# A gated attention block with eight experts: zero rows in front of the expert regions, a join of centred rows, packed biases and new orders at the ends

## The chip, the cores and the metric

The kernel runs on one core of a Trainium2 chip, as one launch. The metric is the device time in microseconds. The kernel before was timed three times: 1199.0 us is the median, 1198.6 the lowest and 1204.22 the highest. One more execution was profiled, and all rows below are from that one: it took 1203.51 us, of which 1201.8 lie between the first and the last instruction.

## The reference, cut to what matters

There are 32 items of 112 rows with 256 columns (x), each with a context of 375 rows. The gates g are single numbers, `_ln` normalises a row to mean 0 and variance 1 with eps = 1e-5, and all is in float32.

```
x   = x + tanh(g_xattn) * cross_attention(layernorm(x), ctx)         # 16 heads of 16
src = layernorm(x)
r   = _ln(src + self_attention(src)) * ln1_g + ln1_b
gates = softmax(r @ gW + gb);  the two largest of 8 keep their score
moe = sum over the two experts e of  score_e * (relu(r @ W1[e] + b1[e]) @ W2[e] + b2[e])
x   = x + tanh(g_ffn) * (_ln(r + moe) * ln2_g + ln2_b)
```

## The kernel before

The program has three stages with a hole between the first two. Each engine (TensorE = PE, VectorE = DVE, ScalarE = ACT, GpSimd = POOL, and SP, which issues loads) has its own instruction stream; they wait for each other by semaphores.

**Attention (0 to about 875 us).** An item passes through some 40 steps, named by a stage letter: N loads and normalises x; A projects keys, values and queries for the cross attention; M finds the maxima of its scores; B does scores, exponentials and weighted values; F makes the first residual sum (x1); C, X and D are the same for the self attention; E makes the expert input, ranks the rows and sends them. The order in which the steps of different items follow each other is written out by hand in three lists: `FIRST` (the start), `ORDER` (a turn that is repeated 14 times, for the middle items) and `LAST` (the end). Every engine walks the same list and does its own part of each step. SP's loads go by the list too: x and the context of an item at `N.load`, the residual at `F.load`, the store of x1 plus a shift at `F.shift`. All weights and biases are loaded behind the first two `N.load`s (`load_weights`, L584): nine biases as columns of 128 partitions in pieces of 4 bytes, six as rows copied to all partitions, the rest singly.

In `E.rank` VectorE gives each row its place in the region of its two experts; a region is a range of rows of the DRAM buffer `sent`. In `E.send` GpSimd scatters the rows there with two indirect DMAs (L735). Each row of 258 numbers carries the score and the row of `kept` to which its result goes back. The last tile of an expert is not full: it reads past the rows that were sent. So that it finds zeros there, SP writes zeros behind the rows of each region: eight DMAs of 352 rows (L576), once the rows of item 29 are ranked, and GpSimd's sends of items 30 and 31 wait for them (`tails_zeroed`, L733). xm, the row buffer, has two slots: item 31's xm waits for the sends of item 29 (L1168).

**The plan.** After the last `E.rank` VectorE works out from the counts which expert and which first row each of the 63 tiles has (L1182 to L1211), TensorE turns the two columns into a row, and VectorE writes them as the integer `table` (L1213). SP waits for all sends and stores (`attention_over`, L632), then for the table, then reads a register from it, then issues the first tile load (L641).

**Experts (about 900 to 1144 us).** 63 tiles of 128 rows. Per tile TensorE transposes the rows (L1485), makes the hidden layer (L1495) and the output (L1507); ScalarE copies the rows and the expert's first weights (L895, L897); VectorE adds the hidden bias with a relu in four parts (L1226), then works out the rows to scatter to (a row whose `back` is 0 was a zero row and goes to a spill area, L1240 to L1244), adds the output bias and scales by the score and adds r (L1246, L1249); GpSimd scatters the tile to `kept` (L749).

**Join (1146 us to the end).** 28 tiles of 128 rows, in a pipeline over four PSUM banks. SP loads the two results of each row (256 KB), TensorE adds them in PSUM by two products with the identity, VectorE does statistics of the row (L1262, L1273), adds eps (L1275), subtracts the mean and scales (L1266), GpSimd raises the variance to the power -1/2 (L760), VectorE multiplies by it and adds the shifted x1 (L1281), and ScalarE's queue stores 128 KB (L910). The first eight tiles are written out, the others run in a loop of four.

Of the kernel before, what the change touches and what calls it, by code (L numbers as in the profile page):

```python
# [48 lines left out]
LAST_KNOWN = NB - 3  # L49
BEHIND = (NB - 1 - LAST_KNOWN) * T + P  # L50
NT = NB * T * TOP // P + E - 1

# [5 lines left out]
def index_of(step):  # L58
    return int(step[len(kind_of(step)):] or 0)
# [64 lines left out]
class Turn:  # L124
# [40 lines left out]
    def before(self, pool, step):  # L165
# [3 lines left out]
        if i < 0:  # L169
# [13 lines left out]
    "F.oN", "C.yT"]  # L183

FIRST = """
    S.set A.k0 A.k1 N.load N.load A.xT N.ln A.k0 A.q S.mask A.v0 N.ln A.xT M.max0 A.q M.max1 A.k1 M.max2 A.v1 M.max3
    A.v0 M.max0 M.mT A.k0 M.max1 W.gate0 N.ln N.ln B.s0 A.k1 A.v1 B.s1 A.xT A.v0 M.max2 B.pv0 M.max3 A.xT A.q B.s2
    A.k0 W.fold M.max0 M.mT N.load A.q M.max1 B.pv1 B.pv2 B.s0 F.oN A.k1 M.max2 F.aT A.v1 M.max3 W.gate1 B.s1 M.mT
    A.v0 N.ln B.s2 W.gate2 A.v1 M.max0 A.xT F.out M.max1 B.pv0 B.pv1 N.load F.res B.pv2 B.s0 F.oN A.k0 M.max2 F.res
    A.k1 B.s1 F.load N.load N.load F.norm C.yT A.v0 M.max3 F.aT N.ln C.qk0 C.qk1 B.s2 M.mT A.q F.out X.max F.norm  # L190
    B.pv0 B.pv1 F.load F.load F.load B.pv2 F.shift M.max0 A.k0 B.s0 F.oN C.v A.xT C.yT M.max1 F.aT A.v1 M.max2 X.mT
    N.ln C.v N.load N.load B.s1 C.qk0 C.qk1 D.s A.k1 F.load A.q C.bias X.max A.v0 F.shift M.max3 A.xT F.out C.bias
    B.s2 M.mT A.q A.k0 M.max0 B.pv0 D.pv M.max1 F.res F.res F.norm E.oN F.load A.v1 B.s0 B.pv1 F.shift B.pv2 C.yT B.s1
    N.load F.oN A.k1 B.s2 X.mT C.bias C.qk0 C.qk1 N.ln M.max2 B.pv0 B.pv1 M.max3 F.aT C.v D.s M.mT A.v0 N.load X.max
    A.xT F.out F.load B.s0 F.shift X.mT A.q A.v1 M.max0 F.res F.res D.pv F.norm B.pv2 D.s F.oN N.ln F.load C.yT A.k0
    N.load M.max1 F.aT A.k1 M.max2 E.aT F.out B.s1 F.shift E.oN F.load E.out C.qk0 C.qk1 F.norm M.max3 B.pv0 B.pv1
    B.s2 E.norm M.mT A.v0 E.gate M.max0 A.xT A.v1 X.max B.pv2 D.pv E.pick F.res B.s0 E.rank X.mT A.q C.bias C.v D.s
    N.ln F.oN C.yT A.k0 N.load M.max1 F.aT A.k1 M.max2 E.copy E.aT F.out B.s1 F.shift E.oN F.load E.out C.qk0 C.qk1
    F.norm M.max3 B.pv0 B.pv1 B.s2 E.norm M.mT A.v0 E.gate M.max0 A.xT A.v1 X.max B.pv2 D.pv E.pick F.res B.s0 E.rank
    X.mT A.q C.bias C.v D.s N.ln F.oN C.yT""".split()  # L200

LAST = """
    E.send E.copy E.send A.k0 M.max1 E.oN E.aT A.k1 M.max2 F.aT C.qk0 B.s1 A.xT F.out C.qk1 M.max3 E.aT E.out B.s2
    F.norm A.v0 M.max0 M.mT A.v1 A.q M.max1 B.pv0 B.pv1 X.max D.pv B.pv2 M.max2 F.oN A.k0 M.max3 C.yT C.v B.s0 F.aT
# [36 lines left out]
     "half": (2, {"M.max", "X.max"})}, BEGIN, END, FIRST, LAST, "SW")  # L241

# [1314 lines left out]
```

## Time and profile before

| what | value |
|---|---|
| median of three runs | 1199.0 us |
| profiled execution, its span | 1203.51 us, 1201.8 us |
| TensorE busy | 1113.0 us (93% of the span) |
| VectorE busy | 828.3 us (69%) |
| ScalarE busy | 687.3 us (57%) |
| GpSimd busy | 268.6 us (22%) |
| moved by DMA | 79.18 MB, mean 66 GB/s |

The shares are averages over stages with different limits; what sets the time in one stretch is read from that stretch. The times in rows are microseconds from the first instruction. L735 is line 735 of the kernel before. In a timeline row stand the start, the duration, the engine, the line, the operation, the output and the inputs, and in brackets how long the engine was idle just before and what ended that. "issue" is time in which the engine waited for nothing that the profile shows. SPq and ACTq are the issuing of DMAs. PEclk is the granted clock of TensorE as a share of 2.4 GHz. Names ending in digits have lost them (x1 reads as x).

### The profile page before, as it was taken

The page shows a single profiled execution, that of the slowest core. Times are in us where ns is not written, and L with a number is a line of the kernel's source. Part 1 is how long each engine was busy: PE and PEld are TensorE (multiplying, and loading weights), DVE is VectorE, ACT ScalarE, POOL GpSimd, SP SyncE. Part 2 cuts the span into 40 slices and gives each one's busy share as a digit, 9 for nine tenths or more (in the row PEclk, how much of TensorE's full clock was granted, in tenths as well). Part 3 has the DMA queues.
Part 4 walks back from the last instruction along what each step waited for, and adds up shares of the span by engine and source line. Part 5 has one row for each costly group of instructions (what it writes and reads, how often), then busy time and mean ns, then how long its engine had stood idle before and what let it go on. Part 6 is the DMA issues. An engine that isn't in the chain of part 4 may idle for free.

```text
span 1201.8 us, 36411 instructions
## 1 busy us (share of the span) xinstructions
PE 1113.0 (93%) x12924; PEld 836.2 (70%) x12925; DVE 828.3 (69%) x2431; ACT 687.3 (57%) x1186; POOL 268.6 (22%) x371
## 2 busy tenths in 40 slices
PE   7999999999999999999999999998609999999964
PEld 4676667777677776676677766666408999999942
DVE  6656577777777777776768686876714666666667
ACT  4667767777777777777676767666303333333200
POOL 1011112112222112222112221222311222222233
PEclk9999999999999999999999999999758999999988
DMA  6102412231111111111101110011146222222174
GB/s 151 39 26 62 121 58 76 69 97 57 42 41 35 34 51 37 38 42 42 34 19 50 49 34 26 29 33 56 44 100 182 78 72 70 70 70 70 53 217 159
DMA packets 66598, 79.18 MB, mean 66 GB/s; under 512 B 14009, under 2 KB 52537, under 8 KB 66329
## 3 DMA queue, kind: packets, MB, share of 16 engines
q1 hardware_dynamic: 52680, 54.24, 16.4%
q0 software_dynamic: 6096, 15.66, 3.9%
q10 hardware_dynamic: 7680, 7.34, 1.9%
q8 instruction: 95, 1.56, 0.5%
q14 instruction: 47, 0.38, 0.1%
HBM read 51.32 MB, written 25.90 MB: 64 GB/s over the span
## 4 chain that ended last, share of the span: by engine, by line
PE 83%; issue 6%; DVE 4%; DMA 3%; ACT 1%; POOL 1%; another core or an unknown queue 1%; SPq 0%; DVEq 0%; ACTq 0%; POOLq 0%
PE bank L1299 13%; PE quad L1309 11%; PE bank L1495 10%; PE quad L1507 9%; PE quad L1321 8%; PE bank L1399 6%; PE sums L1332 6%; PE bank L1446 4%; PE quad L1318 3%; PE bank L1292 3%; PE bank L1435 3%; PE bank L1467 2%; PE bank L1332 2%; PE bank L1416 1%; ACT probs L787 1%
## 5 line engine op out<-in xcount | busy, mean ns | idle before, releaser
L787 ACT ACTIVATE probs<-quad 125x1792 f32<-125x1792 f32 (+1 forms) x128 | 213.2, 1665 | 107.7 <-PE quad L1321 105.8
L1047 DVE TENSOR_REDUCE row_max_A<-quad 112x2 f32<-112x750 f32 x128 | 120.3, 940 | 86.7 <-PE quad L1309 82.4
L865 ACT ACTIVATE scored_half<-quad 112x750 bf16<-112x750 f32 (+1 forms) x160 | 131.7, 823 | 55.4 <-PE quad L1309 48.6
L1495 PE MATMUL bank<-tile_inT,tile_w 128*128 128x128 f32 x1008 | 125.4, 278 | 0.4 <-ACT tile_w L897 0.4
L1049 DVE TENSOR_REDUCE row_max_A<-scored_half 112x2 f32<-112x750 bf16 x128 | 118.9, 929 | 3.8 <-ACT scored_half L865 3.4
L1226 DVE TENSOR_SCALAR hiddenT<-bank,hidden_b 128x128 f32<-128x128 f32 x252 | 70.9, 344 | 72.3 <-PE bank L1495 71.9
L1495 PEld LDWEIGHTS bank<-tile_inT,tile_w 128*128 128x128 f32 x1008 | 120.1, 195 | 0.8 <-ACT tile_w L897 0.8
L1507 PE MATMUL quad<-output_w,hiddenT 128*128 x504 | 119.1, 380 | 0.0
L1309 PE MATMUL quad<-kT_A,qT_A 32*112 32x375 f32 x1024 | 115.3, 519 | 1.0 <-ACT probs L787 0.7
L1299 PE MATMUL bank<-ctxT,wxk 128*128 128x375 f32 x256 | 95.5, 497 | 7.7 <-DMA bxk<-in_bxk_dram 6.0
L749 POOL DMA_INDIRECT kept_dram<-tile_out,take_back x63 | 60.5, 961 | 187.5 <-DVE tile_out L1249 180.9
L694 POOL TENSOR_TENSOR inv_std_N<-moments_N,minus_half 112x1 f32<-112x1 f32 x32 | 17.6, 551 | 375.8 <-DVE moments_N L955 375.8
L1507 PEld LDWEIGHTS quad<-output_w,hiddenT 128*128 128x128 f32 x504 | 90.9, 190 | 10.0 <-issue 0.2
L1399 PE MATMUL bank<-wxv,ctxT 128*125 128x256 f32 x384 | 96.0, 387 | 0.0
L1332 PE MATMUL sums<-probs,values_A 125*32 125x112 f32 x3072 | 88.8, 261 | 3.4 <-issue 3.4
L1332 PEld LDWEIGHTS sums<-probs,values_A 125*32 125x32 f32 x3072 | 72.4, 110 | 25.1 <-issue 22.6
L1321 PE MATMUL quad<-qT_A,kT_A 32*125 32x224 f32 x1536 | 89.4, 349 | 0.0
L735 POOL DMA_INDIRECT sent_dram<-xm,send_row x64 | 62.9, 983 | 76.6 <-issue 31.8
L1399 PEld LDWEIGHTS bank<-wxv,ctxT 128*125 128x125 f32 x384 | 69.6, 194 | 10.2 <-issue 1.9
L1321 PEld LDWEIGHTS quad<-qT_A,kT_A 32*125 32x125 f32 x1536 | 73.2, 183 | 0.0
L895 ACT ACTIVATE tile_inT<-bank 128x256 f32<-128x256 f32 x32 | 12.3, 384 | 103.0 <-PE bank L1485 103.0
L1309 PEld LDWEIGHTS quad<-kT_A,qT_A 32*112 32x112 f32 x1024 | 36.9, 169 | 43.4 <-ACT probs L787 20.1
(225 smaller groups left out, 2057.7 us busy)
## 6 DMA issues: line engine op xcount, KB each, us to landing
ctxT<-in_ctxT_dram SPq DMA_DIRECT2D x32, 375.0 KB, 3.4
tile_in<-sent_dram SPq DMA_DIRECT2D x63, 129.0 KB
join_in<-kept_dram SPq DMA_DIRECT2D x28, 256.0 KB, 3.4
hidden_w<-in_hidden_w_dram SPq DMA_DIRECT2D x8, 512.0 KB, 4.6
output_w<-in_output_w_dram SPq DMA_DIRECT2D x8, 512.0 KB, 5.9
x_in<-in_x_dram SPq DMA_DIRECT2D x32, 112.0 KB, 2.3
x_res<-in_x_dram SPq DMA_DIRECT2D x32, 112.0 KB, 2.0
kept_dram<-x_shift SPq DMA_DIRECT2D x32, 112.0 KB, 3.7
```

The costliest lines, as they stand in the source:

```text
L787: act.activation(probs[0:rows, t.buffer("probs", step), :, :], quad[0:rows, :, 0:U * T], ACT.Exp, scale=SCALE).then_inc(taken[kind_of(step ...
L865: act.activation(scored_half[:, t.buffer("half", step), 0:RT // 2 * n].rearrange("t (r s) -> t r s", s=n), quad[0:T, RT // 2:RT, 0:n], ACT ...
L1047: dve.tensor_reduce(row_max["A"][:, i:P // 2:ROWS], quad[0:T, 0:RT // 2, 0:S], AX_X, ALU.max).then_inc(taken[kind], 1)
L1049: dve.tensor_reduce(row_max["A"][:, P // 2 + i:P:ROWS], scored_half[:, t.buffer("half", step), 0:RT // 2 * S].rearrange("t (r s) -> t r s" ...
L1226: ins = dve.tensor_scalar(hiddenT[:, k, f, :], hidden_bank[k][:, f * P:(f + 1) * P], hidden_b[:, f, bass.ds(e, 1)], 0.0, ALU.add, ALU.max)
L1299: mm = pe.matmul(out, w[:, c, m * P:(m + 1) * P], actT[:, c, :], start=c == 0, stop=c == DC - 1)
L1309: mm = pe.matmul(quad[0:T, i, at:at + n], qT[a][rows, k, c, e, :], kT[a][rows, k, c, :], start=True, stop=True)
L1321: mm = pe.matmul(quad[0:n, i, c * RH * T:(c + 1) * RH * T], kT[a][rows, k, c, j * n:(j + 1) * n], qT[a][rows, k, c, :, :].rearrange("p e t ...
L1332: mm = pe.matmul(out[h * VW:(h + 1) * VW, g * T:(g + 1) * T], values[a][0:n, k, j, g * G + h, :], probs[0:n, b, i, (c * RH + e) * T:(c * R ...
L1399: mm = pe.matmul(bank[0:SC, (j - first) * D:(j - first + 1) * D], ctxT[:, k, c, j * SC:(j + 1) * SC], wxv[:, c, :], start=c == 0, stop=c = ...
L1495: mm = pe.matmul(hidden_bank[k][:, f * P:(f + 1) * P], tile_w[:, k, c, f * P:(f + 1) * P], tile_inT[:, k, c, :], start=c == 0, stop=c == D ...
L1507: mm = pe.matmul(output_bank[k][:, 0:D], hiddenT[:, k, f, :], output_w[:, f, bass.ds(e * D, D)], start=f == 0, stop=f == FC - 1)
```

## The change

Six things are changed together.

- **Zero rows in front.** Each region begins with 128 zero rows, written behind the load of item 5 (`margins_zeroed`), and rows are placed from the 129th on. An expert's last tile now reaches back: it starts so that it ends with the expert's last row, and does some rows of the tile before it again, or reads the zeros in front. Which rows of a tile are new is known per tile from the plan (`row_is_new`); the others go to the spill area (`spill_to`). The loads of zeros behind the regions and both waits on them go.
- **The plan** gets four more instructions on VectorE ahead of the table and three behind it, with one more product on TensorE between them. SP reads the first tile's row ahead of its wait for the sends.
- **Centred rows.** In the expert stage VectorE takes the row's sum with the last operation of a tile, and writes 256 times the row less that sum. The join then needs no mean: ScalarE squares the sum of the two rows and adds up (one more PSUM column holds eps), GpSimd takes the power, VectorE scales and adds.
- **Packed biases.** The host lays nine bias columns, the gates and the gate's weights side by side (`columns`, 44 numbers for each partition) and six vectors behind each other (`rows`); each is one load.
- **Each load a step.** The weight loads (`L.K`, `L.Q`, ...) and the context load (`N.ctx`) have places of their own in the lists.
- **The lists** `FIRST` and `LAST` are ordered anew. They hold the same TensorE steps, as often as before. `ORDER` is the same but for `N.ctx`.

```diff
 # E.rank, E.send, SP
-        elif step == "E.rank" and t.item("E") == LAST_KNOWN:
-            sp.wait_ge(rows_zeroed, 5)
-            sp.wait_ge(rows_known, 1)
-            for e in range(E):
-                row_no = sp.value_load(next_i[0:1, e:e + 1], ...)
-                sp.dma_start(io["sent"][bass.ds(row_no, BEHIND), :]..., zero_row...).then_inc(tails_zeroed, DMA)
+    if n == 5:                                   # behind N.load of item 5
+        sp.wait_ge(rows_zeroed, 5)
+        for e in range(E):
+            sp.dma_start(io["sent"][e * REGION:e * REGION + P, :]..., zero_row...).then_inc(margins_zeroed, DMA)
-            if t.item("E") > LAST_KNOWN:
-                pool.wait_ge(tails_zeroed, E * DMA)
 # SP ahead of the experts
-    attention_over(sp)
+    sp.wait_ge(margins_zeroed, E * DMA)
     sp.wait_ge(table_ready, 1)
...
         first = sp.value_load(table[0:1, bass.ds(n + NT, 1)], ...)
+        if t.base == 0:
+            attention_over(sp)
 # the plan, VectorE
-    dve.tensor_tensor(tile_rest, tile_count, counts[:, 0:1], ALU.add)
+    dve.scalar_tensor_tensor(tile_rest, tile_count, float(-P), counts[:, 0:1], ALU.add, ALU.add)
     step(14)
+    dve.tensor_scalar(tile_want, tile_row, float(P), None, ALU.mult)
     dve.scalar_tensor_tensor(tile_row, tile_row, float(P), tile_rest, ALU.mult, ALU.min)
+    step(16)
+    dve.tensor_tensor(tile_twice, tile_want, tile_row, ALU.subtract)
+    step(17)
     dve.scalar_tensor_tensor(tile_row, tile_expert, float(REGION), tile_row, ALU.mult, ALU.add)
+    step(18)
+    dve.tensor_scalar(tile_row, tile_row, float(P), None, ALU.add)
     dve.wait_ge(table_turned, 1)
     dve.tensor_copy(table, rows_bank[0][0:1, 0:2 * NT]).then_inc(table_ready, 1)
+    dve.tensor_scalar(twice_diag, ident[:, 0:NT], tile_twice, float(P), ALU.mult, ALU.min).then_inc(twice_known, 1)
+    dve.wait_ge(twice_spread, 1)                 # PE: ones x twice_diag into rows_bank[1]
+    dve.tensor_scalar(row_is_new, rows_bank[1][:, 0:NT], tile_f, None, ALU.is_le).then_inc(spill_known, 1)
+    dve.scalar_tensor_tensor(spill_to, row_is_new, 1.0, spill_rows, ALU.is_lt, ALU.mult).then_inc(spill_known, 1)
 # TensorE, ahead of the second tile's transposition
+    if t.base == 1:
+        pe.wait_ge(spill_known, 1)
 # a tile, VectorE
-    dve.tensor_scalar(is_spill, meta[:, 1:2], 0.0, spill_row, ALU.is_equal, ALU.mult)
-    dve.wait_ge(spill_steps, ...)
-    dve.tensor_scalar(spill_row, spill_row, float(P), None, ALU.add)
-    dve.scalar_tensor_tensor(take_back, meta[:, 1:2], -1.0, is_spill, ALU.add, ALU.add)
+    dve.scalar_tensor_tensor(take_back, meta[:, 1:2], row_is_new[:, bass.ds(n, 1)], spill_to[:, bass.ds(n, 1)], ALU.mult, ALU.add)
     dve.tensor_tensor(tile_sum, output_bank[k][:, 0:D], output_b[:, bass.ds(e * D, D)], ALU.add)
-    dve.scalar_tensor_tensor(tile_out, tile_sum, meta[:, 0:1], tile, ALU.mult, ALU.add)
+    dve.scalar_tensor_tensor(tile_raw, tile_sum, meta[:, 0:1], tile, ALU.mult, ALU.add, accum_out=raw_sum)
+    dve.wait_ge(row_summed, ...)
+    dve.tensor_scalar(tile_out, tile_raw, float(D), raw_sum, ALU.mult, ALU.subtract)
 # the join
-    JOIN = Plan(JT, 8, JR, {"A": 0, "B": 1}, ["A.add", "B.norm"], {})
+    JOIN = Plan(JT, 8, JR, {"A": 0, "S": 2}, ["A.add", "S.store"], {})
+    act.wait_ge(join_added, ...)
+    act.activation(join_square, join_bank[k][:, 0:D + 1], ACT.Square, scale=D ** -0.5, accum_out=square_mean).then_inc(join_squared, 1)
+    act.wait_ge(result_made, ...)                # of two tiles back
     act.dma_start(io["out"][bass.ds(n * P, P), :], result[:, k, :])
+    pool.tensor_tensor(join_inv, square_mean, minus_half, ALU.pow).then_inc(join_inverted, 1)
-    dve: bn_stats, scalar_tensor_tensor (subtract the mean, scale), bn_aggr, tensor_scalar (eps), scalar_tensor_tensor (result)
+    dve.wait_ge(join_inverted, ...)
+    dve.scalar_tensor_tensor(join_gain, join_bank[k][:, 0:D], join_inv, ln2_gain, ALU.mult, ALU.mult).then_inc(join_scaled, 1)
+    dve.wait_ge(join_scaled, ...)
+    dve.tensor_tensor(result, join_gain, x1_in[...], ALU.add).then_inc(result_made, 1)
 # biases
-    column(bxk, io["bxk"]) ...                   # nine of these, six row(...), gates, gate_b, gate_w
+    sp.dma_start(columns[:, :], io["columns"][:, :]).then_inc(w_loaded["K"], DMA)
+    sp.dma_start(rows..., io["rows"].partition_broadcast(P)).then_inc(w_loaded["R"], DMA)
 # the end of the lists: TensorE's last steps
-    ... F.out X.max D.pv E.aT E.oN X.mT E.out C.v E.aT C.yT D.s E.out C.qk0 C.qk1 C.v E.rank X.max D.pv E.oN X.mT E.aT D.s E.out D.pv E.rank E.oN E.aT E.out E.rank E.rank
+    ... F.out X.max D.pv E.aT C.v E.oN E.out C.yT X.mT C.qk0 C.qk1 E.aT D.s C.v E.rank E.out X.max D.pv E.oN X.mT E.aT D.s E.out D.pv E.oN E.rank E.aT E.out E.rank E.rank
 # around the last item's values, where SP loads the output biases
-    ... B.s2 E.rank B.pv0 B.pv1 X.max B.pv2 E.aT D.s X.mT F.oN ...
+    ... B.s2 E.rank C.v E.out C.yT X.max B.pv0 B.pv1 B.pv2 D.s F.oN X.mT ...
 # the beginning: A.k0 is the context's key projection, A.v its values
-    ... A.v1 M.max3 A.v0 M.max0 M.mT A.k0 ...
+    ... A.v1 A.v0 M.max3 A.v1 A.xT M.max0 M.mT A.k0 ...
```

## Rows read from the trace of the kernel before

**Rows 1.** Stretches: length, busy us of each engine, granted clock, DMA share, GB/s.
```profile
780.00:870.00 90.00, 76.39 (x1092) 56.57 (x1089) 66.92 (x239) 50.90 (x100) 26.27 (x34) 0.92 0.14 43
822.00:826.00 4.00, 2.35 (x31) 0.89 (x31) 0.03 (x1) 0.00 (x0) 2.88 (x4) 1.00 0.83 302
870.00:900.00 30.00, 0.62 (x4) 0.28 (x4) 5.93 (x41) 0.89 (x4) 4.55 (x5) 0.50 0.50 102
960.00:990.00 30.00, 30.00 (x210) 27.94 (x210) 19.58 (x75) 10.64 (x16) 7.81 (x9) 1.00 0.23 70
1155.00:1160.00 5.00, 4.22 (x17) 2.71 (x16) 4.90 (x18) 0.00 (x0) 2.91 (x4) 1.00 0.94 288
1180.00:1190.00 10.00, 6.78 (x24) 4.06 (x24) 8.93 (x31) 0.00 (x0) 4.25 (x6) 1.00 0.62 202
```

**Rows 2.** Timeline of the end of attention, the plan and the first tile.
```profile
820.16 0.36 SPq L568 DMA_DIRECT2D output_b<-in_output_b_dram  x1
...
864.85 21.96 SPq L576 DMA_DIRECT2D sent_dram<-zero_row  x8
...
865.92 0.94 POOL L735 DMA_INDIRECT sent_dram<-xm,send_row  x1 [0.30 <-DVE xm L1170]
...
872.30 0.48 DVE L1170 SCALAR_TENSOR_TENSOR xm<-r_gain,inv_std_E,ln_b 112x256 f32<-112x256 f32 x1 [1.42 <-DMA sent_dram<-xm,send_row]
...
875.37 0.17 DVE L1118 CAST send_row<-route 112x2 uint32<-112x2 f32 x1
...
877.55 0.16 DVE L1207 SCALAR_TENSOR_TENSOR tile_row<-tile_row,tile_rest 128x1 f32<-128x1 f32 x1
877.75 0.16 DVE L1210 SCALAR_TENSOR_TENSOR tile_row<-tile_expert,tile_row 128x1 f32<-128x1 f32 x1
...
878.36 0.28 DVE L1213 CAST table<-bank 1x126 int32<-1x126 f32 x1 [0.46 <-PE bank L1474]
891.71 0.98 POOL L735 DMA_INDIRECT sent_dram<-xm,send_row  x1 [21.86 <-DMA sent_dram<-zero_row]
893.00 0.94 POOL L735 DMA_INDIRECT sent_dram<-xm,send_row  x1 [0.30 <-issue]
...
904.12 3.78 PE L1495 MATMUL bank<-tile_inT,tile_w 128*128 128x128 f32 x16 [0.36 <-ACT tile_w L897]
```

**Rows 3.** Chain of waits between the last send and the first tile: start, us, what.
```profile
896.12 2.60 DMA sent_dram<-xm,send_row
...
899.76 2.14 DMA tile_in<-sent_dram
```

**Rows 4.** Timeline of one expert tile late in the stage.
```profile
1132.90 1.95 PE L1495 MATMUL bank<-tile_inT,tile_w 128*128 128x128 f32 x16
1132.98 0.21 DVE L1240 TENSOR_SCALAR is_spill<-tile_in,spill_row 128x1 f32<-128x1 f32 x1 [0.59 <-PE quad L1507]
...
1135.01 1.12 DVE L1226 TENSOR_SCALAR hiddenT<-bank,hidden_b 128x128 f32<-128x128 f32 x4 [0.70 <-PE bank L1495]
```

**Rows 5.** Timeline: ScalarE's sum and copy, and join results (first two, last).
```profile
835.95 0.19 ACT L854 ACTIVATION_READ_ACCUMULATOR gate_exp<-logits,minus_max 112x1 f32 x1
...
902.74 0.38 ACT L895 ACTIVATE tile_inT<-bank 128x256 f32<-128x256 f32 x1 [28.51 <-PE bank L1485]
...
1153.51 0.48 DVE L1281 SCALAR_TENSOR_TENSOR result<-join_gain,join_inv,x_in 128x256 f32<-128x256 f32 x1
...
1154.92 0.48 DVE L1281 SCALAR_TENSOR_TENSOR result<-join_gain,join_inv,x_in 128x256 f32<-128x256 f32 x1
...
1196.59 0.48 DVE L1281 SCALAR_TENSOR_TENSOR result<-join_gain,join_inv,x_in 128x256 f32<-128x256 f32 x1
```

**Rows 6.** The line of the stores: ns min/median/max, first and last start.
```profile
L910 ACTq DMA_DIRECT2D out_dram<-result x28: 338/344/378, 1154.0 to 1197.1; - x28
```

**Rows 7.** Timeline of TensorE's two waits for loads at the start.
```profile
6.00 5.34 PE L1299 MATMUL bank<-ctxT,wxk 128*128 128x375 f32 x8 [6.00 <-DMA bxk<-in_bxk_dram]
...
27.82 1.50 PE L1299 MATMUL bank<-ctxT,wxk 128*128 128x375 f32 x4 [1.70 <-DMA ctxT<-in_ctxT_dram]
```

More of the change, by code:

```diff
@@ L178 @@
 ORDER = [
[4 rows of a table removed]
-    "F.oN", "C.yT"]
-FIRST = """
[L186 to L200, printed above, removed]
@@ L240 @@
      "probs": (PROBS, {"B.s", "D.s"}),
-     "half": (2, {"M.max", "X.max"})}, BEGIN, END, FIRST, LAST, "SW")
+     "half": (2, {"M.max", "X.max"})}, BEGIN, END, FIRST, LAST, "SWL")
 TR = 6
@@ L555, in move @@
                         sp.dma_start(x_in[:, k, :], io["x"][bass.ds(n * T, T), :]).then_inc(x_loaded[k], DMA)
+                    elif step == "N.ctx":
+                        n, k = t.item("N"), t.slot("N")
                         if t.later("N", 2):
@@ L582, in move, with load_weights @@
                         sp.dma_start(kept_rows(n, AT_X1), x1_shift[:, k, :]).then_inc(x1_stored[k], DMA)
-            def load_weights(stage):
-                if stage == "K":
+            def load_weights(group):
+                if group == "K":
                     square(wxk, io["wxk"]).then_inc(w_loaded["K"], DMA)
-                    column(bxk, io["bxk"]).then_inc(w_loaded["K"], DMA)
-                if stage == "Q":
+                    sp.dma_start(columns[:, :], io["columns"][:, :]).then_inc(w_loaded["K"], DMA)
+                elif group == "Q":
@@ L589, in load_weights @@
                     square(wxq, io["wxq"]).then_inc(w_loaded["Q"], DMA)
-                    column(bxq, io["bxq"]).then_inc(w_loaded["Q"], DMA)
-                if stage == "V":
+                elif group == "V":
                     square(wxv, io["wxv"]).then_inc(w_loaded["V"], DMA)
-                if stage == "B":
+                elif group == "B":
                     square(wxo, io["wxo"]).then_inc(w_loaded["B"], DMA)
-                    column(bxv, io["bxv"]).then_inc(w_loaded["B"], DMA)
-                    row(bxo, io["bxo"]).then_inc(w_loaded["B"], DMA)
-                    sp.dma_start(gates[:, 0:1], io["g_xattn"].partition_broadcast(P)).then_inc(w_loaded["B"], DMA)
-                    sp.dma_start(gates[:, 1:2], io["g_ffn"].partition_broadcast(P)).then_inc(w_loaded["B"], DMA)
@@ L614, in turn @@
                     return
-                for stage in ("KQV", "BC")[n] if n < 2 else ():
-                    load_weights(stage)
+                if n == 5:
+                    sp.wait_ge(rows_zeroed, 5)
+                    for e in range(E):
+                        sp.dma_start(io["sent"][e * REGION:e * REGION + P, :].rearrange("p (h d) -> p h d", h=2),
+                                     zero_row[:, :].unsqueeze(1).to_broadcast([P, 2, SENT // 2])).then_inc(margins_zeroed, DMA)
                 if n == 6:
@@ L1276, in join_turn @@
[L1276 to L1282 removed]
+                        dve.wait_ge(result_made, t.item("A", 1, -1))
@@ L1471, in _ @@
             ATTENTION.run(pe, turn)
-            pe.wait_ge(plan_steps, 16)
+            pe.wait_ge(plan_steps, 19)
             pe.transpose(rows_bank[0][0:1, 0:NT], tile_expert[0:NT, :], ident[0:NT, 0:NT])
             pe.transpose(rows_bank[0][0:1, NT:2 * NT], tile_row[0:NT, :], ident[0:NT, 0:NT]).then_inc(table_turned, 1)
+            pe.wait_ge(twice_known, 1)
+            pe.matmul(rows_bank[1][:, 0:NT], ones[0:NT, :], twice_diag[0:NT, :], start=True, stop=True).then_inc(twice_spread, 1)
             pe.wait_ge(moe_loaded, 2 * E * DMA)
```

287 lines of the change are left out of this document (151 added, 136 removed), and 8 rows, old and new, of the table ORDER.

## The prediction

> **What bounds the kernel now.** I read the table of stretches first. TensorE is busy in 30.00 of 30 us in the middle of the expert stage [rows 1], and the page's slices show the same for most of the attention stage: there TensorE sets the pace and only its own work counts. Two places are different. From 870 to 900 us TensorE works 0.62 us, at a granted clock of 0.50, the lower of its two levels (1.2 GHz). In the join, from 1180 to 1190 us, VectorE is the busiest with 8.93 of 10 us, and the DMA engines stand at 0.62 [rows 1].
>
> The timeline says what fills the hole at 870. SP issues eight DMAs that write zeros behind the rows of the eight regions; they start at 864.85 and take 21.96 us. GpSimd's second-last pair of sends waits 21.86 us for them, until 891.71 [rows 2]. The chain of waits goes on from there: the last send is counted from 896.12 for 2.60 us, then SP reads the first tile's row from the table (898.72 to 899.76, 1.04), then the first tile load goes out [rows 3]. The table for this read had been there since 878.64 [rows 2]. So 24 us lie between the last send row (875.54) and the first tile load, while three short things are owed: two pairs of sends, a table, a register load.
>
> **The change part by part.** The sum is made against the profiled execution: 1203.5 us, its span of 1201.8 and 1.7 around it. The three timed runs have their median at 1199.0, 4.5 lower; I take the differences over to that.
>
> *The hole.* The zero rows now stand in front of each region and are written behind the load of item 5, some 800 us earlier. With that GpSimd's wait goes. A second wait goes too: the last item's xm stands 1.42 us behind the landing of the pair that GpSimd ended at 865.92; that landed only at 872.3, beside the zeros. At 2.60 us, as the undisturbed last send [rows 3], it would have landed at 868.5, before xm is wanted at 870.88 [rows 2]. So the last send row comes at 875.54 - 1.42 = 874.12. From there: its first send at about 874.3, the second 1.29 later (as 891.71 to 893.00), landed 2.60 after its start: 878.19. The pair before it has its rows one item earlier and is out by then. The plan gets two more dependent steps of 0.20 (as 877.55 to 877.75) and one independent of 0.07: the table is ready at 878.64 - 1.42 + 0.47 = 877.69. SP's read of it now stands ahead of its wait for the sends, 1.04 as before: 878.73. That is later than the sends, so the **table and its read are late next**, and the first tile load goes out at 878.75 instead of 899.76: **-21.0**. TensorE's new wait (spill_known) is for three small VectorE and TensorE instructions behind the table, under 1 us, done before the first tile lands, 2.14 after its issue [rows 3]; queued behind that wait stands the second tile's transposition. Bounds: if 4 us of another wait is found there, -17. If TensorE, idle some 8 us instead of 28, starts its first tile at the higher clock (3.78 now [rows 2], 1.95 later [rows 4]) and half as much is won on the second, another 2.5: -23.5. I take nothing from the clock, since TensorE is thinly used before the hole too (76.39 of 90 us at 0.92 [rows 1]).
>
> *The join.* VectorE has five operations per tile; from the first result at 1153.51 to the last at 1196.59, 27 steps take 1.596 us each [rows 5]. Now it has two, the scaling out of PSUM and behind it an addition, each 0.48 at most (the result's operation [rows 5]): 0.95. The squares go to ScalarE: 0.38 for 256 columns out of PSUM, 0.19 to read a sum [rows 5], 0.34 for the store that it issues [rows 6], with its waits about 1.1. Behind ScalarE's new wait for a result of two tiles back stands the next tile's square, for which GpSimd's power and VectorE wait; at 1.1 per tile that result is there by then. What is next is the transfer: a tile moves 256 KB in and 128 KB out, 393 thousand bytes. From 1155 to 1160 the DMA engines stand at 0.94 with 288 GB/s, so at some 306 full [rows 1]: 1.285 us per tile at the very best, 1.365 at 288. I take 1.36: 27 x (1.596 - 1.36) = **-6.4**. The ends: at 1.60 nothing is gained, at the engines' 1.1 it is 13.4. Fill and drain I leave: the first result comes one chain of square, power, scaling and addition after the first load, as now after statistics and power, and the last store follows its result.
>
> The Trainium skill's page "DMA: Bandwidth & Descriptors" (Specifications) puts HBM's limit for one core at about 358 GB/s, which as an estimate carries a tile in 1.10 us; by that page the join gains 13.4 and the time is 7 us lower. The row at 1155 does not bear it out for this mix: 0.94 busy at 288.
>
> *The expert tiles.* Per tile VectorE loses two one-column operations and the wait between them, about 0.3 from 1132.98 on, and gets a 256-column scaling (0.48 at most), the read of a row sum (0.1) and a wait. The second part, which ends 0.70 ahead of the next activation at 1135.01, grows by some 0.3. VectorE waits 0.59 and 0.70 for TensorE in each tile of 3.73 us [rows 4]: hidden in 62 tiles, and at the last one nothing hides it: **+0.3**. If that cover were gone, each 0.1 us would cost 6.3 in 63 tiles. Behind the new wait for the sum stand only the scaling and the next activation, which waits for TensorE anyway. Without zero rows behind them the tiles reach back and do some rows twice; their number (63) and size stay, and so does the count of scattered rows.
>
> *The start.* Nineteen small loads (single biases in 4-byte pieces, rows, gates) become two. The first matmul waits until 6.00 for such a load of biases; its successor is third in the queue instead of fourth and has 176 bytes in a row: up to 1 us. The matmul at 27.82 waits 1.70 for a context [rows 7]; in the new order one more value step and two transpositions stand in front of it, and the queue ahead of the context is shorter: most of the 1.7. Against that the mask step stands ahead of the first normalisation on VectorE, about 0.5. **-2**, between -3.5 and +2. The eight margin loads (1.06 MB, some 4 us of SP's queue) hold up a residual load that the order puts over 10 us of TensorE work ahead of its use: nothing.
>
> *The end of attention.* The new order holds the same TensorE steps; its last 14, from the last item's self-attention maxima on, stand as they did but for two neighbours that change places. So the tail is as long as before, and what stands ahead of it can change: TensorE is idle 13.6 of the 90 us from 780 [rows 1]. One stall is plain. The 1 MB load of output biases is issued at 820.16 [rows 2], and from 822 to 826 the values' small matmuls come in handfuls, 2.35 of 4 us busy, with nothing that they wait for in the profile and the DMA engines at 0.83 [rows 1]. The new order puts three other steps between that load and those matmuls. I take the idle time of these 4 us, 1.65, and as much again from the rest: **-3**. No row prices a new order: its ends are -11, most of the idle time, and +8, as the loss of more than half as much again.
>
> Sum: -21.0 - 6.4 + 0.3 - 2 - 3 = -32.1. So 1171.4 for the profiled execution, and 1199.0 - 32.1 = **1167** for the median.
>
> **The rivals.** *The join at the engines' pace*, 1.1: -13.4 instead of -6.4, 1160. For it: the DMA engines' share falls to 0.62 where VectorE sets the pace, and 0.94 may be queueing in the first tiles. Against it: the rate beside that share, 288.
> *The join stays*: the store now waits on ScalarE behind a square, and the tiles of the loop (1.6 on average) are already slower than the first ones written out (1.41 from 1153.51 to 1154.92 [rows 5]), so the loop's own waits may set 1.6. Then 1173.
> *The order gives*, -11 instead of -3: 1159. *The order takes or the hole keeps a wait*: +8 at the end of attention, or half of the 21 us stays because the plan or another transfer takes the zeros' place, and the change does not do what it says: 1178.
> *Slower than before*: VectorE becomes the bound of the expert tiles. It decides from 3.73 us of VectorE time per tile; now it has 2.44 (3.73 less the two waits), with the change some 2.75. To end above 1199 a tile has to take 3.73 + 32/63 = 4.24, which asks 1.8 us of an operation whose nearest rows have 0.48; at 4.35 the time is 1206. For it speaks only that no row shows a sum beside a full-width result.
>
> **How the numbers follow.** Chances: forecast 0.46, join fast 0.14, join stays 0.12, order gives 0.10, order takes or hole stays 0.12, VectorE bound or worse 0.06. The forecast's own range is 1161 to 1172. The range for 8 in 10 adds the hole's ends, the join's and part of the order's: 1151 to 1182. About 0.5%, 6 us, is what a measurement of this kernel can tell from no change. All cases but the last lie below 1193: faster 0.92, same 0.04, slower 0.04.
>
> **What would show it.** The first tile load goes out some 4 to 5 us after the last send row, and GpSimd's sends have no long wait ahead of them. Join results lie 1.36 us apart with the DMA engines over 0.9; at 1.1 it is the first rival, at 1.6 the second. Expert tiles still lie 3.73 apart, with VectorE waiting for TensorE. The first wait for a context is gone. It is wrong if the tiles' distance has grown, if the last send row lies later than 875.5, or if a wait over 4 us stands between the plan and the first tile.

## The result, and the profile after

The changed kernel takes 1166.09 us (median of 9 runs, 1164.56 to 1172.08) against 1201.24 for the kernel before (10 runs, 1198.60 to 1205.63): ratio 0.9713, with an interval of 0.9694 to 0.9733. The forecast was 1167, in a range of 1151 to 1182. The profiled execution of the changed kernel took 1164.09 (span 1162.3), 2.0 under its median; that of before, 1203.5, lies 2.3 over its own. So the two traces differ by 39.4 us where the medians differ by 35.2, and some of what is read from one pair of traces is chance; the experiments tell which.

The span in five pieces, cut at the last cast of the send row, the first tile load, the first and the last result [rows 2, 3, 5]:

| piece | before | after | difference | forecast |
|---|---|---|---|---|
| start to last send row | 875.37 | 865.60 | -9.8 | -6.4 |
| last send row to first tile load | 24.4 | 5.1 | -19.3 | -19.6 |
| first tile load to first result | 253.8 | 252.8 | -1.0 | +0.3 |
| first to last result | 43.1 | 34.2 | -8.9 | -6.4 |
| last result to end | 5.2 | 4.6 | -0.6 | 0 |
| span | 1201.8 | 1162.3 | -39.5 | -32.1 |

The stretches of the changed kernel (length, busy us of each engine, granted clock, DMA share, GB/s) that answer to [rows 1]:

```profile
780.00:860.00 80.00, 69.01 (x1059) 51.69 (x1057) 61.94 (x219) 46.94 (x93) 24.88 (x32) 0.97 0.13 38
860.00:880.00 20.00, 7.25 (x38) 6.01 (x39) 9.46 (x58) 4.68 (x10) 4.67 (x6) 0.53 0.25 70
960.00:990.00 30.00, 30.00 (x210) 27.96 (x209) 20.44 (x75) 10.64 (x16) 7.97 (x9) 1.00 0.23 70
1125.00:1130.00 5.00, 4.38 (x20) 3.21 (x18) 3.85 (x10) 2.32 (x10) 2.62 (x5) 1.00 0.90 281
1130.00:1140.00 10.00, 8.40 (x34) 5.59 (x33) 6.70 (x16) 3.81 (x16) 4.82 (x9) 1.00 0.98 319
```

In the stretch with the hole TensorE now works 7.25 of 20 us, where it worked 0.62 of 30; it still fills the expert tiles (30.00 of 30); in the join VectorE no longer sets the pace (6.70 of 10) and the DMA engines have risen to 0.98.

The timeline of the hole, which answers to [rows 2]:

```profile
865.60 0.17 DVE L1115 CAST send_row<-route 112x2 uint32<-112x2 f32 x1
866.58 0.94 POOL L725 DMA_INDIRECT sent_dram<-xm,send_row  x1 [1.63 <-issue]
867.83 0.95 POOL L725 DMA_INDIRECT sent_dram<-xm,send_row  x1 [0.30 <-issue]
869.06 0.28 DVE L1213 CAST table<-bank 1x126 int32<-1x126 f32 x1 [0.46 <-issue]
874.95 3.78 PE L1494 MATMUL bank<-tile_inT,tile_w 128*128 128x128 f32 x16
```

and the chain of waits through it, which answers to [rows 3]:

```profile
867.83 2.59 DMA sent_dram<-xm,send_row
870.73 2.02 DMA tile_in<-sent_dram
```

The 21.86 us of waiting are gone. The table is there at 869.34, and with 1.04 for its read it would let the load go at 870.4; the last send lands at 867.83 + 2.59 = 870.42. The two are late together, and the load goes out at 870.73. The plan got three more instructions ahead of the table, not four as the list of changes says: from the send row to the table pass 3.46 us, 0.47 more than before (2.99). The first tile's matmuls still take 3.78 us, at a granted clock of 0.50, the lower of the two levels.

### The profile page after: what moved, and what is told of

Its sections match the earlier page's. It is cut to its first block and busy times, and to the rows that moved or that the text cites. A ratio compares the mean times of both kernels' runs of the same rounds, so it can differ in the third digit from the quotient of the medians.

```text
span 1162.3 us, 36170 instructions
## 1 busy us (share of the span) xinstructions
PE 1107.7 (95%) x12925; PEld 833.6 (72%) x12926; DVE 821.2 (71%) x2355; ACT 702.1 (60%) x1242; POOL 268.0 (23%) x372
## 5 line engine op out<-in xcount | busy, mean ns | idle before, releaser
L1327 PE MATMUL sums<-probs,values_A 125*32 125x112 f32 x3072 | 86.2, 261 | 0.6 <-issue 0.6
L886 ACT ACTIVATE tile_w<-hidden_w 128x1024 f32 x63 | 66.1, 1049 | 0.0
```

The costliest lines, as they stand in the source:

```text
L1327: mm = pe.matmul(out[h * VW:(h + 1) * VW, g * T:(g + 1) * T], values[a][0:n, k, j, g * G + h, :], probs[0:n, b, i, (c * RH + e) * T:(c * R ...
```

## The experiments

Each kernel was profiled once, and timed beside the kernel before on the same chip.

**The hole alone.** The kernel before with this part of the change only:

```
-    elif step == "E.rank" and t.item("E") == LAST_KNOWN:
-        ... eight loads of a row number, eight DMAs of zeros behind the regions
+    if n == 5:
+        ... eight DMAs of zeros in front of the regions
-    first = sp.value_load(table ...)        # behind the wait for the sends
+    first = sp.value_load(table ...)
+    if t.base == 0: attention_over(sp)
-    is_spill, spill_row, take_back           # three operations per tile
+    take_back = meta * row_is_new + spill_to
```

> The kernel before with the zero rows in front and the tiles that reach back, alone: old orders, old loads, old join. Compared row by row, the two traces give the hole 19.2 us (from the last send row to the first tile load 24.2 before, 5.0 after) and 1.4 for the wait of the last xm. Theory (the parts add): the time falls by 20.6, to 1180 or 1181, and the first tile load goes out some 5 us behind the last send row. Rival (the new order of the last steps shortens the hole, and with the old one another wait fills half of it): 1190 or more, with a wait over 4 us between the last send row and the first tile load.

Measured: 1181.87, ratio 0.9849 (0.9828 to 0.9870), so 18.1 us. Its timeline:

```profile
877.35 0.17 DVE L1114 CAST send_row<-route 112x2 uint32<-112x2 f32 x1
878.35 0.95 POOL L732 DMA_INDIRECT sent_dram<-xm,send_row  x1 [1.75 <-issue]
879.60 0.94 POOL L732 DMA_INDIRECT sent_dram<-xm,send_row  x1 [0.30 <-issue]
880.82 0.28 DVE L1212 CAST table<-bank 1x126 int32<-1x126 f32 x1 [0.46 <-issue]
882.53 4.85 SPq L639 DMA_DIRECT2D tile_in<-sent_dram  x5
```

From send row to load 5.2 us, with the old order of the last items: the zero rows made the hole, not the order. The time lacks 2.5 us against the theory's 20.6; its interval, 15.6 to 20.6 us, just reaches that. Its profile is of the slowest of the four runs (1186.08), and it loses 3.3 us at the start: the transposition of item 10's maxima starts at 265.6 us (262.3 in before). For 1.4 of them the trace has a reason. SP issues the early zero writes (68.3 to 74.2) ahead of a residual load; GpSimd waits for that load until 79.60, where it had it at 69.85 in before, and TensorE stands idle behind it:

```profile
79.60 0.72 POOL L707 TENSOR_TENSOR x_res<-x_res,bxo 112x256 f32<-112x256 f32 x1 [14.92 <-DMA x_res<-in_x_dram]
81.43 0.38 PE L1293 MATMUL bank<-ident,y 112*128 112x112 f32 x2 [1.43 <-DVE y L956]
```

Neither before nor after, nor the kernel after with the old order of the first items (below), has such a wait there.

**The join alone.** The kernel before with the centred rows and the new join:

```
-    scalar_tensor_tensor(tile_out, tile_sum, meta, tile, mult, add)
+    scalar_tensor_tensor(tile_raw, tile_sum, meta, tile, mult, add, accum_out=raw_sum)
+    tensor_scalar(tile_out, tile_raw, D, raw_sum, mult, subtract)
-    ... bn_stats, bn_aggr, + eps, power, scaling, result
+    ACT: Square with accum_out;  POOL: power;  DVE: scaling, addition
```

> The kernel before with the centred rows and the new join alone; the zero rows stay behind the regions. Theory (the parts add, and the DMA engines set the join's pace at some 320 GB/s): results 1.24 us apart, the time from the last tile's output to the end falls from 58.5 to 48.6, the whole by 9.5 to 10, to about 1191; the expert tiles stay 3.73 apart, since VectorE's extra scaling lies in its waits for TensorE. Rival (the scaling shows where the old spill operations stay on VectorE too): tiles 3.9 to 4.0 apart, 11 to 17 us given back, the time 1202 to 1208.

Measured: 1195.49, ratio 0.9963 (0.9946 to 0.9980), only 4.4 us; neither theory is whole. The results lie 1.370 us apart, not 1.24. And the tiles have slowed: from the first tile load to the last output 247.6 us pass, 243.5 in before and 243.0 in after, so 0.065 per tile more than before. The old spill operations and the new scaling together no longer fit under TensorE's work; the runs with copies below fit that.

**The two orders.** The kernel after with the old FIRST, and with the old LAST, each context load right behind its item's load and the weights' loads where they stood:

```
-    A.k0 N.ctx S.set S.mask A.k1 N.ln N.ln A.xT L.K A.k0 N.load A.q A.v0 ...
+    S.set A.k0 A.k1 N.load N.ctx L.K L.Q L.V N.load N.ctx L.B L.C0 L.C1 L.C2 L.C3 L.R A.xT ...
```

> The kernel after with the old order of the first ten items; the biases stay packed, each load stands right behind the load it stood behind before, all else as after. At the tenth item the new kernel is 5.4 us ahead in the traces; of that 1.1 is the shorter wait for the first load of biases. Theory (the order of the steps gives the rest, 4.3): 1170 to 1171. Rival (the packed loads, nineteen fewer in SP's queue, give it): 1166 to 1167, as after.

Measured: 1166.34, ratio 0.9726 (0.9701 to 0.9752): the rival. Item 10's transposition starts at 257.0 us, as in after (256.9). Its waits of TensorE in the first 200 us (in total, times, longest):

```profile
PE bank L1294 <- DMA columns<-in_columns_dram: 5.6, 1, 5.6
PE quad L1313 <- DVE row_max_A L1044: 0.6, 1, 0.6
PE quad L1313 <- DVE maxT_C L1063: 0.4, 1, 0.4
```

The wait of 1.7 for a context [rows 7] is gone with the old order too. With the packed loads it is gone in either order; the new order of the first items gives nothing that shows.

> The kernel after with the old order of the last items, each context load right behind its item's load; all else as after. From the middle of the attention stage to the last send row the new kernel gains 3.0 us beside the xm wait of 1.4. Theory (the order gives them): 1169 to 1170, with TensorE's matmuls of the values in handfuls behind the load of output biases again. Rival (the missing zero writes free SP and the DMA queues at the end, the order gives nothing): 1166 to 1167.

Measured: 1172.94, ratio 0.9786 (0.9767 to 0.9805), 6.6 over the kernel with the old first items on the same chip: the theory's side. In the profiles, from item 10's transposition to the last send row, the old last items take 610.9 us here and 611.8 in the hole alone; the new ones take 608.7 in after, and 608.3, 607.5, 610.9, 607.8 and 608.4 in the five other experiments that leave this stretch alone, 608.6 on average. So 2.7 us are seen there on average, though one of the new ones (610.9) is no faster than the old; the rest of the 6.6 the profiles don't show. The handfuls are back. TensorE's timeline of this kernel:

```profile
818.14 0.41 PE L1327 MATMUL sums<-probs,values_A 125*32 125x112 f32 x6 [0.33 <-issue]
818.87 0.40 PE L1327 MATMUL sums<-probs,values_A 125*32 125x112 f32 x5 [0.33 <-issue]
819.59 0.40 PE L1327 MATMUL sums<-probs,values_A 125*32 125x112 f32 x5 [0.31 <-issue]
```

**The load of output biases.** Whether that load makes the handfuls, as the forecast said, one more wait in the kernel before tells:

```
                         keys_over(sp)
+                        sp.wait_ge(made["C.qk"], NB * 2)
                         sp.dma_start(output_b ...)
```

> The kernel before with one more wait ahead of the 1 MB load of output biases: it goes out when the last queries and keys of the self-attention are made (about 845 us) instead of at 820. In the 8 us behind that load TensorE stands idle 2.93 us in the profile of before, 2.40 and 2.43 in the two kernels that keep its order, 2.34 with the old last items in the new kernel, and 0.00 to 0.39 where three other steps stand between the load and the values' small matmuls. Theory (the load delays them): the matmuls from 820 to 828 run without gaps, idle 1.0 us or less there, and a stall of its own size, or less, stands at the new place. Rival (the order of those steps alone, whatever the load does): idle 2.3 to 2.9 us in the same 8 us as before.

Measured: 1201.43 against 1202.56, no difference that a single run can tell. From 820 to 828 us TensorE stands idle 2.38 us, where it was 2.93 in before: the rival. The load's row, and TensorE's timeline:

```profile
L569 SPq DMA_DIRECT2D output_b<-in_output_b_dram x1: 361/361/361, 846.3 to 846.3; - x1
```
```profile
821.08 0.41 PE L1333 MATMUL sums<-probs,values_A 125*32 125x112 f32 x6 [0.34 <-issue]
821.86 0.39 PE L1333 MATMUL sums<-probs,values_A 125*32 125x112 f32 x4 [0.36 <-issue]
822.60 0.26 PE L1333 MATMUL sums<-probs,values_A 125*32 125x112 f32 x1 [0.35 <-issue]
```

The load is 26 us later, and the values' matmuls come in handfuls as before. So the load does not make them, and the forecast's cause falls. In after the same picture stands elsewhere, far from that load (first two rows), while at the place of the forecast all 96 matmuls of the values run through without a gap (third row):

```profile
565.55 0.42 PE L1327 MATMUL bank<-probs,values_C 112*32 112x112 f32 x4 [0.17 <-issue]
566.30 0.41 PE L1327 MATMUL bank<-probs,values_C 112*32 112x112 f32 x4 [0.33 <-issue]
817.12 2.51 PE L1327 MATMUL sums<-probs,values_A 125*32 125x112 f32 x96
```

Where the handfuls come, many small matmuls stand close together: at 565 the 32 of the self-attention's values behind 32 of the other, at 818 and 821 values behind values and self-attention maxima. But the 96 at 817.12, right behind the 32 of self-attention scores, stand as close and don't stall, so closeness alone isn't the cause either. The releaser is "issue", nothing that the profile shows; what makes the handfuls stays open.

**What bounds the join.** Eight load buffers instead of four, with twelve tiles written out instead of eight; and, apart from it, most stores left out, and with them the waits of results for a free result buffer:

```
-JOIN = Plan(JT, 8, JR, ...)
+JL = 8
+JOIN = Plan(JT, 12, JL, ...)
-    sp.wait_ge(join_added, t.item("A", 1, 1 - JR))
+    sp.wait_ge(join_added, t.item("A", 1, 1 - JL))
```
```
+    if not t.later("S", JR) or t.base >= JT:
         act.dma_start(io["out"] ...)
```

> The kernel after with eight buffers for the join's loads instead of four (the four result buffers and PSUM banks stay). In four profiles with the new join the results lie 1.27, 1.36, 1.37 and 1.38 us apart on average, 0.96 where no load is waited for. Theory (bytes: the DMA engines are full at some 320 GB/s, so 393 thousand bytes take 1.23): the distance becomes 1.23 to 1.25 in every execution, the loads begin without waiting for the first sums, and the time falls by 2 to 5 against after. Rival (the four loads in flight set the pace, each 3.5 to 3.8 us from issue to landing): with eight the distance falls to the engines' 0.96, and the time by 8 to 11.

> The kernel after with only the first four and the last two of the 28 stores of the join; so the output of the others is left out, and a tile moves 262 thousand bytes instead of 393. Theory (bytes): at 320 GB/s 0.82 us per tile, less than the engines' 0.96: the results come 0.95 to 1.05 us apart. Rival (four loads in flight): the distance stays at 1.25 to 1.38.

Measured: eight buffers 1163.64, ratio 0.9701 (0.9668 to 0.9735), not separable from after by its interval; the distance of the results is 1.211. Without the stores one run took 1165.1, and the distance is 1.185: below the rival's 1.25, above the theory's 1.05. A stretch of each, first with eight buffers, then without stores:

```profile
1134.00:1144.00 10.00, 8.07 (x32) 5.01 (x30) 6.29 (x16) 3.34 (x15) 4.58 (x8) 1.00 1.04 360
```
```profile
1134.00:1144.00 10.00, 8.68 (x38) 6.45 (x37) 6.96 (x17) 4.28 (x18) 4.65 (x9) 1.00 0.75 228
```

A third of the bytes less gives 0.08 us of 1.27, at a share of 0.75: so bytes alone don't bound it. From 1124 to 1144 us eight loads in flight move 344 GB/s at a share of 1.01, where four move 304 at 0.94, and 353 at 1.01 in their last 5 us: so 319 at a share of 0.98 was not full either.

What bounds it, the chain of waits shows (start, us, what). First after, then the kernel with eight buffers:

```profile
1126.84 3.52 DMA join_in<-kept_dram
1131.81 3.74 DMA join_in<-kept_dram
```
```profile
1125.62 3.95 DMA out_dram<-result
1130.14 4.66 DMA out_dram<-result
1135.34 4.20 DMA out_dram<-result
```

In after the chain goes from load to load, with a tile's sum between them: 4.97 us for the four tiles that share the four buffers, 1.24 per tile. That is a quarter of a buffer's round: the landing of its load (median 3.5 us in after) and what passes until the sum has freed it and the next load is issued, 4 x 1.267 - 3.5 = 1.6. Without stores the landing is 2.9, which with the same 1.6 makes 1.13; 1.185 is measured. With eight load buffers the loads are ahead (the last is issued at 1143.9), and the chain goes from store to store: there are still four result buffers, and a result waits until the store of four tiles back has landed. From the first of these stores to the third pass 9.72 us for eight tiles, 1.22 per tile; VectorE waits 6.1 us for them from 1125 to 1155, against 1.4 in after. From 1145.06 on the results come 0.96 to 1.16 apart but for one, the engines' own pace. So the theory has the size of what eight buffers give, but not by bytes; the rival is right about why four loads give 1.27, and missed that the four result buffers come next. More result buffers were not tried.

**The cover of the expert tiles.** Two and four more copies of a tile on VectorE, ahead of the addition of the output bias:

```
+        dve.wait_ge(spared, ...)    # copies of two tiles back
...
+    for i in range(2):          # 4 in the second kernel
+        dve.tensor_copy(spare[:, k, i, :], tile).then_inc(spared, 1)
     dve.tensor_tensor(tile_sum ...)
```

> The kernel after with two more copies of a tile (128x256, into memory that nothing reads) on VectorE in every expert tile, about 0.35 to 0.42 us each, so 0.7 to 0.84. VectorE waits 0.59 and 0.63 us for TensorE in a tile of 3.73 now. Theory (those waits are the cover): nothing or less than 0.05 us per tile, the stage from the first tile load to the last output at 243 to 246 us. Rival (the two waits don't add up, each covers only what stands in front of it): a third of the copies shows, 0.2 to 0.3 per tile, 256 to 262 us.

> The same with four copies, 1.4 to 1.7 us per tile: more than the two waits of 1.22 together. Theory: VectorE has become the bound, the tiles lie 3.9 to 4.2 apart, the stage takes 255 to 273 us and the waits of VectorE for TensorE are gone. Rival (VectorE's time per tile has room beyond those waits): 243 to 246 us.

Measured: from the first tile load to the last output 259.5 us with two copies and 284.6 with four, against 243.0 (times 1182.47 and 1209.75, one run each). With two that is the rival's; with four it is above the theory's 273, and the rival falls. The two rows each of VectorE that give the length of the copies, after, with two, with four:

```profile
1099.37 0.22 DVE L1246 SCALAR_TENSOR_TENSOR take_back<-tile_in,row_is_new,spill_to 128x1 uint32<-128x1 f32 x1 [0.59 <-PE quad L1506]
1099.50 0.42 DVE L1248 TENSOR_TENSOR tile_sum<-quad,output_b 128x256 f32<-128x256 f32 x1
```
```profile
1103.24 0.22 DVE L1249 SCALAR_TENSOR_TENSOR take_back<-tile_in,row_is_new,spill_to 128x1 uint32<-128x1 f32 x1 [0.41 <-issue]
1103.78 0.42 DVE L1253 TENSOR_TENSOR tile_sum<-quad,output_b 128x256 f32<-128x256 f32 x1
```
```profile
1103.34 0.22 DVE L1249 SCALAR_TENSOR_TENSOR take_back<-tile_in,row_is_new,spill_to 128x1 uint32<-128x1 f32 x1 [0.29 <-issue]
1104.28 0.42 DVE L1253 TENSOR_TENSOR tile_sum<-quad,output_b 128x256 f32<-128x256 f32 x1
```

The first to the second row: 0.13, 0.54 and 0.94, so the copies add 0.41 and 0.81 per tile. They cost 16.5 / 63 = 0.26 and 41.6 / 63 = 0.66. Both times 0.15 us is hidden, not the 1.2 of the two waits; the second pair of copies adds 0.40 and shows whole. Where the rest went, the waits of VectorE from 900 to 1090 us show (total, times, longest), in after and with four copies:

```profile
DVE hiddenT L1234 <- PE bank L1494: 32.3, 45, 1.1
DVE take_back L1246 <- PE quad L1506: 13.7, 27, 0.6
```
```profile
DVE hiddenT L1236 <- issue: 28.9, 41, 1.2
DVE take_back L1249 <- issue: 13.0, 41, 0.7
```

With four copies VectorE waits for TensorE no more, and still stands idle 42 us of 190 in front of the same two instructions, for nothing that the profile shows (11.5 us of this kind in after). With two copies it still waits 19.9 us for TensorE ahead of the hidden layer, and yet 0.26 of 0.41 shows: a wait in one place did not cover an operation in another. In the code each of the two instructions has a load of the expert's number into a register ahead of it; that these are the time was not tried.

**The clock of the first tiles.** Small matmuls of a constant into a bank that nobody reads, while TensorE would stand idle; then together with eight join buffers; then more of them:

```
+    def keep_busy(n):
+        for i in range(n):
+            pe.matmul(quad[:, 3, 0:P], ident, hidden_w[:, 0, 0:P], start=True, stop=True)
     ... 8 (12) ahead of the last rank, 9 (10) ahead of the table, 8 (15) behind it, 30 (34) ahead of the join
```

> The kernel after with small matmuls of a constant into an unused bank, their result read by nothing, where TensorE stands idle: 8 ahead of the last item's rank, 9 ahead of the table, 8 behind it, 30 ahead of the join. Theory (the first tiles run at TensorE's lower clock because it stood idle): the first tile's sixteen matmuls take 1.95 instead of 3.78, the transpositions ahead of them half as long, and the first sums of the join too; 2 to 3.5 us less than after. Rival (those matmuls stand in the queue ahead of real ones, and the clock rises no earlier): first tile 3.78, the table or the tile some 1 us later, the time as after or 1 us more.

> Both edits together, the small matmuls in the idle stretches and eight buffers for the join's loads. If the two act in different stages, their gains add: by the theories of the two runs 4 to 8 us less than after, 1158 to 1162; by the rival of the first (engines' pace in the join) 1153 to 1156; if neither gives anything, 1166.

> As the kernel with small matmuls in the idle stretches and eight join buffers, with more of them: 12 ahead of the last rank, 10 ahead of the table, 15 behind it, 34 ahead of the join. In the run with 8, 9 and 8 the last of them ended 1.2 us ahead of the tile's landing and the first tile's matmuls took 3.40 instead of 3.78. Theory (TensorE has to be kept at work until the tile lands): 1.95 to 2.5 us for them, 1 to 1.5 us less from the first tile load to the last output, the whole 1161 to 1162. Rival (what the engine did earlier decides): 3.4 again, 1163, or more where the small matmuls now stand ahead of the tile.

Measured: 1164.39, ratio 0.9704 (0.9674 to 0.9733); with eight buffers 1162.90, 0.9688 (0.9660 to 0.9716); with more of the small matmuls 1161.77, 0.9668 (0.9653 to 0.9683). Only the last one's interval lies clear of after's: it beats both kernels. The first two stay under what their theories gave, and the last, which differs from the second in the number of small matmuls alone, is not separable from it by time. TensorE's timeline of the second, then of the third:

```profile
871.44 2.05 PE L1335 MATMUL quad<-hidden_w,ident 128*128 128x128 f32 x16
874.73 0.41 PE L1494 MATMUL bank<-ident,tile_in 128*128 128x128 f32 x2 [1.23 <-DMA tile_in<-sent_dram]
875.86 0.60 PE L1494 MATMUL sums<-ident,tile_in 128*128 128x128 f32 x2 [0.73 <-DMA tile_in<-sent_dram]
876.55 3.40 PE L1504 MATMUL bank<-tile_inT,tile_w 128*128 128x128 f32 x16
```
```profile
870.78 3.62 PE L1335 MATMUL quad<-hidden_w,ident 128*128 128x128 f32 x30
874.23 0.38 PE L1494 MATMUL bank<-ident,tile_in 128*128 128x128 f32 x2
875.18 0.44 PE L1494 MATMUL sums<-ident,tile_in 128*128 128x128 f32 x2 [0.57 <-DMA tile_in<-sent_dram]
876.03 2.05 PE L1504 MATMUL bank<-tile_inT,tile_w 128*128 128x128 f32 x16 [0.41 <-ACT tile_w L887]
```

The first expert matmuls take 3.40 where TensorE stood idle 1.23 us before the tile and 0.73 behind its first transpositions (granted clock 1.00 until 875.9, then 0.50 from 876.55 to 878.25), and 2.05 where it worked until the tile came (1.00 throughout). More small matmuls changed two things, the gap and what the engine had done before: at 866 to 870 it still ran at the lower clock in the second kernel (18 records in 3.70 us, granted 0.59), at 865 to 868 at the higher in the third (20 in 2.48, granted 1.00). Which of the two counts is not shown. The stage from the first tile load to the last output falls from 243.0 in after to 241.1, and from there to the first result from 9.8 to 8.7.

## Why the prediction was right, and where it was not

**The hole** was read rightly, and sized rightly: 19.3 us less from send row to load where 19.6 was forecast, and the hole alone shows it too. One step in it missed: the first send was put 0.2 us behind its row, but GpSimd starts it 0.8 behind (865.77 to 866.58), which in the kernel before lay hidden behind the zeros. So the sends land when the table is read (870.42 and 870.4), where the forecast had the table alone as last, and the load goes out 0.3 us later than worked out. That the early zero writes cost nothing held in after, and with its packed loads in the old order too; in the hole alone, with the old loads, they cost TensorE 1.4 us. Nothing came from the clock, as forecast; that something could, the last experiment shows.

**The join** came out near its size by a reason that was only half right. The 1.36 us were taken from bytes at 288 GB/s. The seven profiles with the new join, four buffers and all stores have 1.267 (after), 1.275, 1.303, 1.355, 1.357, 1.370 and 1.382, on average 1.33, so 27 x (1.60 - 1.33) = 7.3 where 6.4 was forecast; after's own 8.9 is the lucky end. It is the transfer that the tiles wait for, but by the way of four loads in flight, not by a full rate. The step that failed is the reading of [rows 1]: a DMA share of 0.94 was taken for 0.94 of the full rate, so 306 GB/s; 360 were reached over 10 us. The Trainium skill's page "DMA: Bandwidth & Descriptors" (Specifications) has about 358 GB/s as the limit for one core. The run with eight buffers stands near that over these 10 us (360) and above it over the first five of them (389); the 1.10 us per tile worked out from it were not reached (1.211).

**The expert tiles** stayed at 3.73 us, as forecast, but the cover was mis-sized: 0.59 + 0.70 us of waits [rows 4] were taken as cover. In after, with waits of 0.59 and 0.63, 0.15 is what still hides, an eighth. From take_back (is_spill before) to the end of tile_out VectorE now takes 1.46 us (1099.37 to 1100.83 in after) against 1.32 (1132.98 to 1134.30 in before): 0.14 more, of which nothing shows. The join alone, with both the old and the new operations, takes 0.40 more than before, and 0.065 of it shows: so before the change some 0.3 us were free, a quarter of the 1.29, and the change used half. The slower rival was nearer than its chance of 0.06 said: its point of decision was put 1.0 us of VectorE time per tile beyond the change (3.73 - 2.75), and lay at 0.15.

**The start** was forecast at -2. Item 10's transposition comes at 262.3 us in before, 263.2 and 259.3 in two experiments with the same code up to there, and at 256.9 to 258.5 in all with the packed loads. Of before's own 5.4 us against after, a part is the granted clock. The same stretch, in before and in the kernel with the late load of output biases (259.3), whose code is the same up to there:

```profile
60.00:65.00 5.00, 5.00 (x39) 3.42 (x31) 2.10 (x5) 2.28 (x3) 1.24 (x2) 0.69 0.01 3
```
```profile
60.00:65.00 5.00, 4.71 (x44) 3.03 (x43) 1.65 (x6) 3.44 (x5) 1.24 (x2) 1.00 0.09 14
```

Where the clock stayed at 1.00, the packed loads give 259.3 - 256.9 = 2.4 us, one profile against the like. Their waits fit: the first load's falls from 6.00 to 4.9, and the context's 1.7 is gone. So the size was about right, and the step that failed is the division: it gave part of the context's 1.7 to the new order; the order gives nothing that shows, the loads all.

**The end of attention** was forecast at -3 and gave 2.7 in the profiles, by the wrong cause. The stall beside the load of output biases is real, and gone in after; but it stays when the load is moved away. That the size came out is luck: the new order has stalls of the same kind in other places.

So the forecast of the time stood on one well-read term of 20 us. The four small ones ended near their sizes on reasons that the experiments bore out in part (the join, the start) or not at all (the cover, the load of output biases).

## What to carry to other kernels

Idle time of an engine ahead of an instruction is not cover until something put there has cost nothing: add a known operation once and see how much of it shows. A loop with a few loads in flight has a pace of a buffer's whole round over their number, and a DMA share near 1 does not say that more loads in flight would move no more; but when they do, the next ring of buffers, here that of the results, may set nearly the same pace. A stall that stands beside a transfer is not yet made by it; moving the transfer alone is one run.

## What the runs showed of the hardware that was not expected

- A DMA share of 0.98 went with 319 GB/s (four loads in flight, 1130 to 1140), and 1.04 with 360 (eight, 1134 to 1144), in the same loop.
- VectorE bound the expert tiles at a busy share of 0.75 (67.82 of 90 us from 960 to 1050 with four copies); the rest was idle time put down to "issue".
- TensorE's granted clock was 0.69 in one stretch of one execution and 1.00 in another of the same code, worth (1 - 0.69) x 5 = 1.6 us of the start.
- After gaps of 1.23 and 0.73 us 16 matmuls ran mostly at the lower clock again (3.40 us; 3.78 at the lower, 1.95 at the higher; granted clock 0.50 from 876.55 to 878.25), though the small ones just before had run at the higher (2.05 us for 16 records).
- 96 small matmuls ran through in 2.51 us in one place, and the like came in handfuls of mostly 4 to 6 each 0.73 us in others, with no releaser in the profile.
